# Last feed-forward stage as three float32r passes, and three row norms fused with the residual additions in front of them

## The edit

The norms in front of the ternary, memory and last stage are taken tile by tile by a new helper, `RowNorm`, inside the last block of the stage in front: as soon as a tile of X is added, VectorE takes its moments, ScalarE the root, VectorE scales it; ahead of the ternary stage VectorE also quantises the tile there, ahead of the other two TensorE turns it, ScalarE copies the high part and VectorE subtracts for the low part. The block with the semaphore clears is gone: SyncE clears them during the ternary stage, where it also loads the first two blocks of the memory stage, and GpSimd splits the first of them behind its last multiplication. The load of the mask stays in the memory stage. The last stage uses float32r parts, as the memory stage does: ScalarE cuts the high part of each decoded unit of weights, VectorE the low part (GpSimd for the down weights), and the same is done for the gated activations. The decoded weights go through two buffers and the parts through rings of three and two in place of tiles that hold all of them. Two units are decoded inside the stage in front.

```diff
+    def clear_retired(self, sp):
+        for sem in self.old_handles:
+            sp.sem_clear(sem)
...
+class RowNorm:
+    def __init__(self, k, ctx, tag, x_added, parts=None):
+        self.k, self.x_added, self.parts = k, x_added, parts
...
+    def take_moments(self, dve, t):
+        nc = self.k.nc
+        dve.wait_ge(self.x_added, t + 1)
+        nc.vector.bn_stats(self.stats[:, t, :], self.k.X[:, t, :]).then_inc(self.stats_done, 1)
+        dve.wait_ge(self.stats_done, t + 1)
+        nc.vector.bn_aggr(self.moments[:, t, :], self.stats[:, t, :]).then_inc(self.moments_done, 1)
+    def root(self, act, t):
+        act.wait_ge(self.moments_done, t + 1)
+        self.k.nc.scalar.activation(self.std[:, t:t + 1], self.moments[:, t, 1:2], ACT.Sqrt, bias=self.k.eps5[:, :])\
+            .then_inc(self.std_done, 1)
+    def scale(self, dve, t):
+        nc = self.k.nc
+        dve.wait_ge(self.std_done, t + 1)
+        nc.vector.reciprocal(self.rstd[:, t:t + 1], self.std[:, t:t + 1]).then_inc(self.rstd_done, 1)
+        dve.wait_ge(self.rstd_done, t + 1)
+        nc.vector.tensor_scalar(self.k.U[:, t, :], self.k.X[:, t, :], self.moments[:, t, 0:1], self.rstd[:, t:t + 1],
+                                ALU.subtract, ALU.mult).then_inc(self.normed, 1)
+    def turn(self, pe, t, bank):
+        pe.wait_ge(self.normed, t + 1)
+        for c in range(DC):
+            mm = self.k.nc.tensor.transpose(self.k.ps[:, bank, c * P:(c + 1) * P], self.k.U[:, t, c * P:(c + 1) * P],
+                                            self.k.ident[:, :])
+        mm.then_inc(self.turned, 1)
+    def place(self, act, t, bank):
+        act.wait_ge(self.turned, t + 1)
+        out = self.parts[0] if self.parts else self.k.UT
+        self.k.nc.scalar.copy(out[:, :, t * P:(t + 1) * P], self.k.ps[:, bank, :].rearrange("p (c n) -> p c n", n=P))\
+            .then_inc(self.placed, 1)
+    def place_rest(self, dve, t, bank):
+        dve.wait_ge(self.placed, t + 1)
+        cols = slice(t * P, (t + 1) * P)
+        self.k.nc.vector.tensor_tensor(self.parts[1][:, :, cols], self.k.ps[:, bank, :].rearrange("p (c n) -> p c n", n=P),
+                                       self.parts[0][:, :, cols].bitcast(F32), ALU.subtract).then_inc(self.rest_placed, 1)
...
+                row_norm.take_moments(dve, t)
+                row_norm.scale(dve, t)
+                dve.wait_ge(row_norm.normed, t + 1)
+                quantise_rows(nc, quantise_step, XQ[:, t, :], k.U[:, t, :], peak[:, t:t + 1], scale[:, t:t + 1],
+                              back[:, t:t + 1], TMP[:, :])
...
+            for n in range(2):
+                memory.load_block(sp, a, n, n)
+            k.clear_retired(sp)
...
+            memory.first_parts(pool)
...
+                row_norm.take_moments(dve, t)
+                row_norm.scale(dve, t)
+            for t in range(TILES):
+                row_norm.place_rest(dve, t, t)
+            dve.wait_ge(row_norm.rest_placed, TILES)
...
+            for t in range(TILES):
+                row_norm.root(act, t)
+                if t:
+                    row_norm.place(act, t - 1, t - 1)
+            row_norm.place(act, TILES - 1, TILES - 1)
...
+            for t in range(TILES):
+                row_norm.turn(pe, t, t)
...
+    def first_parts(self, pool):
+        pool.wait_ge(self.block_loaded[0], 16)
+        self.nc.gpsimd.tensor_copy(self.HIGH[0][:, :, :], self.RAW[:, 0, :, :]).then_inc(self.high_done, 1)
+        pool.wait_ge(self.high_done, 1)
+        self.nc.gpsimd.tensor_tensor(self.LOW[0][:, :, :], self.RAW[:, 0, :, :], self.HIGH[0][:, :, :].bitcast(F32),
+                                     ALU.subtract).then_inc(self.low_done, 1)
...
-        norm_stage(k, "n4_", first_loads, on_pool=first_parts, parts=(UH, UL))
...
+                row_norm.turn(pe, t - 2, 4 + t - 2)
+            for t in range(TILES - 2, TILES):
+                row_norm.turn(pe, t, 4 + t)
...
+                row_norm.take_moments(dve, t)
+                if t in (1, 2):
+                    weights.decode(dve, t - 1)
+                row_norm.scale(dve, t)
+                if t == 3:
+                    for done in range(2):
+                        row_norm.place_rest(dve, done, 4 + done)
+            for t in range(TILES - 2, TILES):
+                row_norm.place_rest(dve, t, 4 + t)
+            dve.wait_ge(row_norm.rest_placed, TILES)
...
+RING = 3
...
+    def decode(self, dve, u):
...
+        if u >= 2:
+            self.wait_low(dve, u - 2)
+        nc.vector.scalar_tensor_tensor(self.RAW[:, u % 2, 0:n], mag.bitcast(mybir.dt.float16), 16384.0, scales,
+                                       ALU.mult, ALU.mult).then_inc(self.decoded, 1)
...
+    def cut_high(self, act, u):
+        act.wait_ge(self.decoded, u + 1)
+        self.k.nc.scalar.copy(self.parts_of(u)[0], self.RAW[:, u % 2, 0:self.width(u)]).then_inc(self.high_cut, 1)
+    def cut_low(self, eng, vector, u):
+        high, low = self.parts_of(u)
+        eng.wait_ge(self.high_cut, u + 1)
+        vector.tensor_tensor(low, self.RAW[:, u % 2, 0:self.width(u)], high.bitcast(F32), ALU.subtract)\
+            .then_inc(self.low_cut[self.order[u][0] == "down"], 1)
...
+            for u in sorted(set(down_unit)):
+                weights.cut_low(pool, nc.gpsimd, u)
...
+            def lower(m):
+                dve.wait_ge(h_high, m + 1)
+                if m >= RING:
+                    dve.wait_ge(down_used, m - RING + 1)
+                nc.vector.tensor_tensor(HL[:, m % RING, :], H[:, m % 2, :], HH[:, m % RING, :].bitcast(F32),
+                                        ALU.subtract).then_inc(h_low, 1)
+            for m in range(2):
+                weights.cut_low(dve, nc.vector, pair_unit[m])
+            weights.decode(dve, down_unit[0])
             for m in range(FC):
+                if m + 2 < FC:
+                    weights.decode(dve, pair_unit[m + 2])
                 gate(m)
                 if m + 2 < FC:
-                    decode_pair(dve, m + 2)
+                    weights.cut_low(dve, nc.vector, pair_unit[m + 2])
+                lower(m)
                 if m % 2 == 0 and m + 2 < FC:
-                    decode_down(dve, m + 2)
+                    weights.decode(dve, down_unit[m + 2])
...
+            def cut_high(u):
+                kind, n = weights.order[u]
+                if kind == "pair" and n >= RING:
+                    act.wait_ge(up_ready, n - RING + 1)
+                if kind == "down" and n >= 2:
+                    act.wait_ge(down_used, 2 * (n - 1))
+                weights.cut_high(act, u)
+            def round_h(m):
+                act.wait_ge(h_done, m + 1)
+                if m >= RING:
+                    act.wait_ge(down_used, m - RING + 1)
+                nc.scalar.copy(HH[:, m % RING, :], H[:, m % 2, :]).then_inc(h_high, 1)
+            for u in range(3):
+                cut_high(u)
             for m in range(FC):
+                if m + 2 < FC:
+                    cut_high(pair_unit[m + 2])
                 act.wait_ge(gate_ready, m + 1)
                 if m >= 2:
                     act.wait_ge(h_done, m - 1)
                 nc.scalar.activation(SG[:, m % 2, :], ps[:, 2 * (m % 2), :], ACT.Silu).then_inc(gated, 1)
+                round_h(m)
+                if m % 2 == 0 and m + 2 < FC:
+                    cut_high(down_unit[m + 2])
...
                 for half, ready in ((0, gate_ready), (1, up_ready)):
+                    out = ps[:, 2 * (m % 2) + half, :]
                     for g in range(DC):
-                        col = (2 * g + half) * P
-                        mm = nc.tensor.matmul(ps[:, 2 * (m % 2) + half, :], W[:, m, col:col + P], k.UT[:, g, :],
-                                              start=g == 0, stop=g == DC - 1)
+                        high = weights.WH[:, m % RING, (2 * g + half) * P:(2 * g + half + 1) * P]
+                        nc.tensor.matmul(out, high, UH[:, g, :], start=g == 0, stop=False)
+                        nc.tensor.matmul(out, high, UL[:, g, :], start=False, stop=False)
+                    weights.wait_low(pe, pair_unit[m])
+                    for g in range(DC):
+                        low = weights.WL[:, m % RING, (2 * g + half) * P:(2 * g + half + 1) * P]
+                        mm = nc.tensor.matmul(out, low, UH[:, g, :], start=False, stop=g == DC - 1)
                     mm.then_inc(ready, 1)
             def down(m):
-                pe.wait_ge(h_done, m + 1)
-                pe.wait_ge(down_decoded, m // 2 + 1)
+                pe.wait_ge(h_low, m + 1)
+                weights.wait_low(pe, down_unit[m])
+                high, low = (part[:, m // 2 % 2, m % 2 * D:(m % 2 + 1) * D] for part in (weights.DH, weights.DL))
                 for t in range(TILES):
-                    mm = nc.tensor.matmul(ps[:, 4 + t, :], HT[:, m, t * P:(t + 1) * P], DW[:, m, :],
-                                          start=m == 0, stop=m == FC - 1)
```

(104 more changed lines are left out.)

226 lines of the change are left out of this document (133 added, 93 removed).

## What the kernel has to compute

```python
x = x + cross_attention(_layernorm(x), ctx_2048, ctx_2048)   # 16 heads, 4096 keys
x = x + mixer(_layernorm(x), ...)                            # SSD scan, projection with out_proj
x = x + ternary_ffn(_layernorm(x), ...)                      # rows quantised to 8 bits, weights to -1, 0, 1
x = x + memory_attention(_layernorm(x), ctx_2048, mask)      # one head of 512, float32
x = x + diff_attention(_layernorm(x), ...)
x = x + fp4_ffn(_layernorm(x), ...)

def fp4_ffn(x, ...):                                         # inner width 1408 = 11 x 128
    w_gu, w_down = dequant_fp4(gate_up), dequant_fp4(down)   # value of the 4-bit code * scale of its group
    gate, up = split(x @ w_gu.T)
    y = (silu(gate) * up) @ w_down.T
    return y / sqrt(mean(y * y, -1) + 1e-6)
```

## Baseline

| what | value |
|---|---|
| median of 3 executions | 1381.89 us (1381.41 to 1383.6) |
| profiled execution, its own time | 1379.57 us |
| profiled execution, span in the trace | 1377.8 us |
| mean granted TensorE clock | 0.926 of full speed |
| TensorE matmuls busy | 1180.3 us (86%) |
| VectorE busy | 872.0 us (63%) |
| ScalarE busy | 576.7 us (42%) |
| GpSimd busy | 452.1 us (33%) |

### Its profile

How to read it: one execution, slowest core, us unless ns; L and a number is a source line. 1 busy time by engine, 2 the same in 40 slices (tenths; PEclk the granted TensorE clock), 3 DMA queues, 4 the chain that set the end, 5 groups by cost and what they waited for, 6 DMA issues and landing times. The chain is left out here.

```text
span 1377.8 us, 24518 instructions
## 1 busy us (share of the span) xinstructions
PE 1180.3 (86%) x8250; PEld 671.3 (49%) x8250; DVE 872.0 (63%) x1315; ACT 576.7 (42%) x724; POOL 452.1 (33%) x247
## 2 busy tenths in 40 slices
PE   2789999899899997797888586799999698877998
PEld 1245545454455554344554233588888344643443
DVE  5967777677677762485766464666766428756432
ACT  1056767566576565254322062433554112521001
POOL 3367878687677776003600041100000300000000
PEclk9999999999999998898559788799999799998999
DMA  6765545455543111522300000555452314000000
GB/s 192 194 175 181 154 151 184 132 163 155 168 146 115 47 47 41 244 77 92 107 31 0 31 1 1 185 197 198 152 176 99 123 62 191 3 0 0 1 0 31
DMA packets 78018, 146.27 MB, mean 106 GB/s; under 512 B 10864, under 2 KB 48752, under 8 KB 72304
## 3 DMA queue, kind: packets, MB, share of 16 engines
q1 hardware_dynamic: 75568, 143.80, 32.1%
q10 hardware_dynamic: 2368, 1.31, 0.4%
HBM read 115.19 MB, written 1.05 MB: 84 GB/s over the span
## 5 line engine op out<-in xcount | busy, mean ns | idle before, releaser
L516 DVE TENSOR_REDUCE MX<-ps 128x512 f32 x448 | 293.1, 689 | 106.4 <-PE ps L671 85.5
L439 POOL TENSOR_TENSOR PS<-PR 128x1024 f32<-128x1024 f32 x128 | 302.2, 2377 | 117.5 <-ACT PR L578 117.2
L578 ACT ACTIVATE PR<-ps 128x1024 f32<-128x1024 f32 x256 | 251.7, 1023 | 136.2 <-PE ps L696 111.9
L671 PE MATMUL ps<-KST,QST 96*128 96x512 bf16 (+1 forms) x448 | 160.9, 389 | 21.5 <-issue 8.0
L696 PE MATMUL ps<-QST,KST 128*128 (+1 forms) x1024 | 160.4, 276 | 3.7 <-ACT PR L578 3.1
L709 PE MATMUL ps<-PR,V 128*32 128x256 f32 x2048 | 136.8, 385 | 0.0
L696 PEld LDWEIGHTS ps<-QST,KST 128*128 (+1 forms) x1024 | 99.0, 98 | 50.7 <-issue 7.8
L1869 ACT CAST HIGH<-RAW 128x2048 fp32r<-128x2048 f32 x31 | 59.2, 1911 | 84.3 <-PE ps L1815 48.8
L1934 DVE TENSOR_TENSOR LOW<-RAW,HIGH 128x2048 fp32r<-128x2048 f32 x31 | 71.1, 2292 | 24.0 <-ACT HIGH L1869 24.0
L709 PEld LDWEIGHTS ps<-PR,V 128*32 128x32 f32 x2048 | 54.3, 109 | 63.9 <-issue 37.9
L671 PEld LDWEIGHTS ps<-KST,QST 96*128 (+1 forms) x448 | 44.0, 98 | 83.7 <-issue 48.4
(11 more groups left out here) (361 smaller groups left out, 1995.7 us busy)
## 6 DMA issues: line engine op xcount, KB each, us to landing
KF<-in_ctx_t SPq DMA_DIRECT2D x32, 512.0 KB, 4.0
V<-in_ctx_v SPq DMA_DIRECT2D x64, 256.0 KB, 2.9
RAW<-in_mem_t SPq DMA_DIRECT2D x16, 1024.0 KB, 4.8
RAW<-in_mem SPq DMA_DIRECT2D x16, 1024.0 KB, 4.8
KST<-KHI SPq DMA_DIRECT2D x252, 64.0 KB, 2.0
ABS<-in_ternary SPq DMA_DIRECT2D x24, 512.0 KB, 4.5
KST<-KMID SPq DMA_DIRECT2D x128, 64.0 KB, 2.1
XN<-in_ternary SPq DMA_DIRECT2D x12, 512.0 KB, 3.5
```

The costliest lines, as they stand in the source:

```text
L439: nc.gpsimd.tensor_tensor(PS[:, i, :], PR[:, 2 * (i % 2), :], PR[:, 2 * (i % 2) + 1, :], ALU.add)\
L516: nc.vector.reduce_max(MX[:, j, q, bass.ds(2 * it + blk, 1)], ps[:, ROW_BANK[n], :], AX_X).then_inc(row_maxed, 1)
L578: nc.scalar.activation(PR[:, i % 4, :].rearrange("p (a n) -> p a n", a=2), ps[:, 2 * (i % 2):2 * (i % 2) + 2, :], ACT.Exp).then_inc(probs_ ...
L671: mm = nc.tensor.matmul(ps[:, bank, :], QST[0:SPLIT, bass.ds(g, 1), j, q * P:(q + 1) * P].rearrange("p g t -> p (g t)"), kst[0:SPLIT, j, b ...
```

## Forecast, written ahead of the run

The prediction took the last stage to be set by a chain over VectorE and ScalarE, not TensorE. The two borders and the last stage free 10 + 11 + 15 = 36 us, giving 1346 us, range 1332 to 1359.

## On the chip

Change in run time: -1.6%.

| what | before | after |
|---|---|---|
| median, us | 1382.27 (4 executions, 1381.41 to 1383.6) | 1359.91 (4 executions, 1357.48 to 1363.54) |
| ratio, 95% interval | | 0.9837 (0.9819 to 0.9855) |
| profiled execution, its own time | 1379.57 | 1363.54 |
| its span | 1377.8 | 1361.7 |
| mean granted TensorE clock | 0.926 | 0.921 |

The kernel is 22.4 us (1.6%) faster; 36 were forecast, and 1359.9 lies just above the range. The profiled execution is the slowest of its four: its cross-attention stage, which the change does not touch, ended 2.6 us later than in the trace before (in the eight traces of this study the first residual addition of that stage starts anywhere from 544.8 to 547.5 us). So the traces are compared stretch by stretch.

The account below looks back on a forecast made before the run.

Parts of the forecast that it names:

- Border from the mixer to the ternary stage: Last residual addition to the ternary stage's first TensorE work: about 5 us and the meeting remain, freeing 10 us.
- Border to the memory stage: Ternary to memory stage: four tiles at 2.8 us on VectorE, last turn and low parts end near 863, freeing 12 us.
- The mask, loaded later: Memory stage: loading the mask later gives back about 1 us of the 12 freed at its border.
- The last stage's start: Start of the last stage stays near 1257, since two decodes fill VectorE in front of it.
- TensorE alone: Last stage: 132 products cost 396 x 0.215 = 85 us in place of 114, which alone would free 28.
- A chain over VectorE and ScalarE: Last stage: decode and the VectorE and ScalarE work behind it average over 9 us a chunk against TensorE's 7.7.
- The five terms listed: Last-stage chunk: decode 2.9, high part and silu 1.6, gate 0.7, low part 1.2, activation low part 0.6; given as 7.3 us.
- some more: Last stage: unsized extra chain time beside GpSimd; next to its cast one VectorE scaling took 2.1 us, not 0.54.
- The stage at about 100 us, 15 freed: Last stage: the chain, not TensorE, sets it at about 100 us, so 15 us are freed.
- The way to slower: Last stage: waits drop TensorE to half clock, 170 us, 56 more; kernel 1417 us; chance of slower 0.02.

## Afterwards

### Why the prediction was wrong

Predicted were 1346 us, from 1332 to 1359, as three terms: 10 us at the border from the mixer to the ternary stage, 11 at the border to the memory stage (12, less 1 for the later mask), 15 in the last stage. Measured were 1359.9, so the direction held and the gain was 22.4 us in place of 36.

The main cause of the gain is what was done at the two borders around the ternary stage: the norms fused with the additions, and the semaphore clears taken out of the way. With these alone and the float32 last stage the kernel took 1369.2 us, 12.6 less than before. How much of it is the norms and how much the clears no run shows; in the kernel before, 9.2 us passed at the second border between the last addition and the first instruction of the norm.

The gain fell short in three places, by distances in the traces: the last stage and its norm gave 7.3 us in place of 15, the ternary stage lost 4.2 where nothing was put down, and the memory stage lost 5.6 in place of 1. The first two have one cause in common, GpSimd's subtraction of low parts out of SBUF, which blocks a VectorE scalar_tensor_tensor with both inputs in SBUF until it has ended: 4.0 us in one piece in the ternary stage, and 2.1 us for each of five units on the chain of work that paces the last stage. With the subtraction moved to where VectorE waits for TensorE, the ternary stretch fell from 65.9 to 61.7 us, its old length; with GpSimd taken out of the last stage the kernel fell to 1348.7 us. In the last stage the blocking is not the only thing that holds the chain long: the order of ScalarE's high part and silu does as much (1348.1 us with the silu first), and taking away either one brings the chain down to TensorE's own pace, below which the stage cannot fall.

- Border from the mixer to the ternary stage, forecast as 5 us and the meeting of all engines behind the last addition and so 10 us freed: right. The stretch shrank by 10.1 us.
- Border to the memory stage, forecast as four tiles at 2.8 us without the clears and so 12 us freed: right. The tiles came 2.7 us apart, and the stretch shrank by 12.2 us.
- What failed here is that these were taken as the whole effect on the two stages. The change also moves GpSimd's 4.5 us subtraction from the start of the memory stage into the ternary stage, and no term stood for that: 4.2 us lost.
- The mask, loaded later, was to give back about 1 us: mis-sized; the memory stage lost 5.6 us. The mask's conversion stood first in ScalarE's order, with the second key block's high part behind it, and TensorE stood 5.1 us, in place of 0.6, for the low part that follows. With the second block split ahead of the mask 2.7 us came back; that the remaining 2.9 are the second conversion fits the trace and was not tried.
- The last stage's start, forecast to gain nothing from the norm that is fused ahead of it: right; the way from the differential attention's first addition shrank by 0.9 us.
- TensorE alone needing 396 x 0.215 = 85 us in the last stage: too low. The 0.215 is half of what one instruction of a float32 product took, and stood in no row; the row beside it gave 0.24. Back to back an instruction took 0.232 us, 92 us in all, and with TensorE busy throughout the stage took 96.
- A chain over VectorE and ScalarE, and not TensorE, setting the stage: right in mechanism. Two chunks took 18.8 us; with a third of TensorE's products left out they still took 18.8, and with the silu taken ahead of the high part, which takes ScalarE's 1.05 us cut off the chain, the kernel fell to 1348.1 us.
- Its size, over 9 us a chunk: 9.4 were measured, in part by luck. The five terms listed add to 7.0 us and not to 7.3, so to 8.45 a chunk with a down unit in every second one. The chain without the blocking is just that (18.8 - 2.1 for two, 8.4 a chunk); the blocking adds 1.05 a chunk, and stood in the forecast only as "some more". The slip in the sum made up for a part of it.
- The stage at about 100 us, 15 freed: this step failed. Its first product to its last took 108.0 us, and 6.4 us were freed up to the first addition. The forecast had multiplied the steady pace by eleven chunks. Measured were 5.1 us for the first low parts and the first down unit ahead of the loop, 13.2 for its first chunk (whose silu also waits for a table load of 1.28 us), 74.3 for the eight chunks behind it at 9.3 each, and 15.4 for the last two, which TensorE paces: together 108.
- The way to slower, half clock throughout the stage, did not come: the granted clock was 0.92, and fell to half only in short pieces behind waits.

The terms as measured, 10.1 - 4.2 + 12.2 - 5.6 + 0.9 + 6.4, give 19.8 us, within the scatter of the 22.4 measured (the four executions of the changed kernel lie 6 us apart, and up to 2.7 of that can come from the untouched first stage).

### What to carry to other kernels

Before work is given to an idle GpSimd, or moved in time, look at what VectorE does beside it: an instruction with two SBUF inputs on the critical chain was lengthened here by the rest of a GpSimd subtraction that reads SBUF, so either the GpSimd work goes where VectorE waits for another engine, or VectorE does it. Where two engines hand a unit back and forth, their order inside the loop is worth as much as their speed: one cut behind the silu in place of ahead of it gave 11.8 us, and taking GpSimd's work away gave 11.2. Either change alone brought the chain down to TensorE's pace, so the two should not add; both together were not tried. And a stage's time is its start plus pace times units plus its end, each taken from rows; a pace that is right does not make the sum right.

### What the runs showed of the hardware

- A scalar_tensor_tensor on 128x2 numbers took 4.15 us beside a GpSimd subtraction of 128x2048 and 0.16 without; one on 128x1024 took 3.31 us beside GpSimd's 2.6 us and 1.22 without. A TENSOR_REDUCE with one SBUF input took 0.16 us beside the same GpSimd instruction.
- The cost of work added to a chain can be nothing: with the down units' low parts moved to VectorE, 1.22 us more for each of them, its wait for ScalarE fell from 1.67 us to 0.53.
- The granted clock was lower where TensorE waited on the chain: in the last stage 0.92 with these waits, 0.82 with a third of the products left out and longer waits, and 0.98 to 0.99 with TensorE busy throughout. Behind some of the waits, one of 3.25 us and one of 1.84 us among them, the next products took 0.43 us in place of 0.23, the lower level of the clock (1.2 in place of 2.4 GHz), so such a stall costs more than its own length. Waits are not all of it: without any wait in the stage the clock was 0.99 in the kernel before and 0.97 with only the two borders changed.
